# Half of the value weights asked for later, and the values computed and evicted by halves, in a transformer layer kernel

### Which function is being tuned?

```python
# per sequence: x is 2048 x 1024; 16 heads of 64; window of 128 keys back
xn = layernorm(x)
g = xn @ Wg.T + bg                     # "genes", 1024 x 1024 weights
v = xn @ Wv.T + bv                     # "values", 1024 x 1024 weights
corr = ((g_i . g_j / (|g_i| |g_j| + 1e-8)) * mask + 1) / 2
denom = mean_j(corr) + 0.5
fitness = 1 / (denom * sum_i(1 / denom))
attn = softmax(corr * fitness where mask, else -1e10)
x = x + (attn @ v) @ Wo.T + bo
y = square(relu(layernorm(x) @ W_fc.T)) @ W_proj.T
out = x + (spikes of 5 steps of a leaky integrator driven by y) / 5
```

### Which lines change?

The second half of the value weights is asked for only when the fifth tile of x has landed. The halves of the values move by one half: step 3 holds half 0 of tile 0, steps 4 to 9 hold half 1 of tile t - 4 and half 0 of tile t - 3, and step 10 holds half 1 of tile 6; from step 11 on nothing moves. ScalarE evicts each half of the values (128x512) for itself, where it evicted both (128x1024) at once, up to tile 13. The semaphores count halves accordingly.

```diff
--- before.py
+++ after.py
@@ -277,14 +277,9 @@
 
     def values_at(t):
 
-
-        if t in (2, 3):
-            return [(0, t - 2)]
-        if t < 2:
-            return []
         if t < 10:
-            return [(t - 3, 0), (t - 3, 1)]
-        return [(t - 4, 0), (t - 4, 1)] if t > 10 else []
+            return [(v, nh) for v, nh in ((t - 4, 1), (t - 3, 0)) if v >= 0]
+        return [(6, 1)] if t == 10 else [(t - 4, 0), (t - 4, 1)]
 
     def wait_turned(engine, t, second):
 
@@ -380,7 +375,7 @@
             sp.dma_start(out=xtd[tt, :, :], in_=xt2[tt % 2][:]).then_inc(s_xst[tt % 2], 16)
 
 
-        sp.wait_ge(s_V, NT - 2)
+        sp.wait_ge(s_V, 2 * NT - 4)
         sp.wait_ge(s_inv, NT)
         for t in range(NT - 3, NT):
             wait_turned(sp, t, False)
@@ -430,8 +425,10 @@
         gp.wait_ge(s_bd, 16)
         gp.wait_ge(s_x[0], 32)
         gp.wait_ge(s_x[1], 32)
-        for nh in range(2):
-            load_cols(wv_sb, wvT, nh, s_wv[nh])
+        load_cols(wv_sb, wvT, 0, s_wv[0])
+
+        gp.wait_ge(s_x[0], 48)
+        load_cols(wv_sb, wvT, 1, s_wv[1])
         def load_wfc(k):
             dst = wfcA[:, 4096 * k:4096 * (k + 1)] if k < 4 else wfcB[:, 4096 * (k - 4):4096 * (k - 3)]
             gp.dma_start(out=dst, in_=wfcT[128 * k:128 * (k + 1), :]).then_inc(s_wfc, 16)
@@ -499,13 +496,13 @@
             for nh in halves:
                 if v == 0 and nh == 0:
                     te.wait_ge(s_bb, 1)
-                elif v < NT - 3 and nh == 0:
-                    te.wait_ge(s_vev, v)
+                elif 0 < v < NT - 3:
+                    te.wait_ge(s_vev, 2 * v - 1 + nh)
                 elif v == NT - 3 and nh == 0:
 
                     te.wait_ge(s_cv, 2)
-                elif v == NT - 2 and nh == 0:
-                    te.wait_ge(s_vev, NT - 2)
+                elif v == NT - 2:
+                    te.wait_ge(s_vev, 2 * NT - 5 + nh)
                 elif v == NT - 1:
                     te.wait_ge(s_vh, nh + 1)
                 if v == 0:
@@ -514,10 +511,7 @@
                     mm = te.matmul(bank(value_bank(v) + nh), xnT[v % NX][:, 128 * k:128 * k + 128],
                                    wv_sb[:, 1024 * k + 512 * nh:1024 * k + 512 * nh + 512],
                                    start=(k == 0), stop=(k == NC - 1))
-                if v >= NT - 2:
-                    mm.then_inc(s_Vh, 1)
-                elif nh == 1:
-                    mm.then_inc(s_V, 1)
+                mm.then_inc(s_Vh if v >= NT - 2 else s_V, 1)
 
         def genes(t, nh):
             if nh == 0:
@@ -734,9 +728,9 @@
                 if d > 0:
                     te.wait_ge(s_ln, d)
                 else:
-                    te.wait_ge(s_vev, NT - 3)
+                    te.wait_ge(s_vev, 2 * NT - 6)
                 if d == 1:
-                    te.wait_ge(s_vev, NT - 2)
+                    te.wait_ge(s_vev, 2 * NT - 4)
                 weigh(d, "ones", bank(5), s_den)
                 if d > 0:
                     te.wait_ge(s_pv, d)
@@ -838,7 +832,7 @@
             ve.wait_ge(s_cm, nh + 1)
             if nh == 0:
 
-                ve.wait_ge(s_V, NT - 5)
+                ve.wait_ge(s_V, 2 * NT - 10)
             ve.tensor_tensor(cvec[:, 512 * nh:512 * nh + 512], bank(nh),
                              bo_sb[:, 512 * nh:512 * nh + 512], ALU.add).then_inc(s_cv, 1)
 
@@ -900,7 +894,7 @@
                 q = d - 1
                 g = q // 4
                 if q == 0:
-                    ve.wait_ge(s_V, NT - 2)
+                    ve.wait_ge(s_V, 2 * NT - 4)
                 elif q == 4:
                     ve.wait_ge(s_Vh, 4)
                 ve.wait_ge(s_rec, q + 1)
@@ -995,12 +989,13 @@
         def out_x(t):
             sc.wait_ge(s_trx, t + 1)
             if t >= NX:
-                sc.wait_ge(s_V, t - NX + 1)
+                sc.wait_ge(s_V, 2 * (t - NX + 1))
             sc.activation(xnT[t % NX][:], psT[0][:], AF.Identity).then_inc(s_xT, 1)
 
-        def out_v(v):
-            sc.wait_ge(s_V, v + 1)
-            sc.activation(vtile(v), bank(value_bank(v), 2), AF.Identity).then_inc(s_vev, 1)
+        def out_v(v, nh):
+            sc.wait_ge(s_V, 2 * v + nh + 1)
+            sc.activation(vtile(v)[:, 512 * nh:512 * nh + 512], bank(value_bank(v) + nh),
+                          AF.Identity).then_inc(s_vev, 1)
 
         def normed(t):
             sc.wait_ge(s_nm, t + 1)
@@ -1056,10 +1051,10 @@
             else:
                 inverse(t - 1)
             for v, nh in values_at(t):
-                if nh == 1:
-                    out_v(v)
+                out_v(v, nh)
         inverse(NT - 1)
-        out_v(NT - 4)
+        out_v(NT - 4, 0)
+        out_v(NT - 4, 1)
 
         def exps(u):
             sc.wait_ge(s_S, u + 1)
@@ -1081,7 +1076,8 @@
                 exps(2 * d)
                 exps(2 * d + 1)
             if d == 0:
-                out_v(NT - 3)
+                out_v(NT - 3, 0)
+                out_v(NT - 3, 1)
             if 0 < d <= ND:
                 q = d - 1
                 sc.wait_ge(s_den, q + 1)
```

### What did one profiled run look like?

How to read it: one execution, slowest core, us unless ns; L and a number is a source line. 1 busy time by engine, 2 the same in 40 slices (tenths; PEclk the granted TensorE clock), 3 DMA queues, 4 the chain that set the end, 5 groups by cost and what they waited for, 6 DMA issues and landing times.

```text
span 769.4 us, 12698 instructions; the slowest of 8 cores (766.3 to 769.4 us)
## 1 busy us (share of the span) xinstructions
PE 713.3 (93%) x4225; PEld 341.4 (44%) x4292; DVE 469.3 (61%) x734; ACT 276.6 (36%) x464; POOL 46.7 (6%) x44
## 2 busy tenths in 40 slices
PE   3489999988988889989999999999999999999996
PEld 1234444435555545434444444444444444444442
DVE  1579999858988887543246643165743265643457
ACT  3346666448788877333100133100233000332000
POOL 1013223120000000000000000000000000000000
PEclk9899999999999999999999999999999999999998
DMA  8698997376789959999412200122200023100031
GB/s 157 116 215 153 175 185 145 69 119 144 166 180 202 219 180 181 228 202 192 120 55 68 77 21 0 55 65 76 80 1 1 1 80 84 56 1 0 15 96 55
DMA packets 62912, 81.45 MB, mean 106 GB/s; under 512 B 36737, under 2 KB 41217, under 8 KB 61826
## 3 DMA queue, kind: packets, MB, share of 16 engines
q1 hardware_dynamic: 52226, 57.58, 27.5%
q0 software_dynamic: 10624, 23.07, 21.5%
HBM read 75.39 MB, written 19.92 MB: 124 GB/s over the span
## 4 chain that ended last, share of the span: by engine, by line
PE 75%; DVE 9%; issue 6%; DMA 5%; ACT 5%; DVEq 0%; ACTq 0%; SPq 0%; POOLq 0%
PE ps L668 28%; PE ps L692 27%; PE ps L514 5%; PE ps L530 5%; ACT e L1071 3%; PE ps L716 3%; DMA wg_sb<-wgT 2%; DMA x2d<-x 2%; PE psT L488 2%; DVE cnt L959 1%; PE ps L636 1%; DMA xa<-xin 1%; DVE st L760 1%; DVE pvT L910 1%; DVE x L897 1%
## 5 line engine op out<-in xcount | busy, mean ns | idle before, releaser
L1077 ACT ACTIVATE frb<-ps 128x512 f32<-128x512 f32 x128 | 76.4, 597 | 314.4 <-PE ps L668 297.7
L882 DVE TENSOR_TENSOR hA<-frb 128x512 bf16<-128x512 f32 x96 | 64.7, 690 | 79.6 <-ACT frb L1077 79.6
L959 DVE SCALAR_TENSOR_TENSOR cnt<-ps,cnt 128x512 bf16<-128x512 f32 x128 | 88.6, 692 | 15.8 <-DVE cnt L954 5.4
L692 PE MATMUL ps<-wpB,hA 128*128 128x512 bf16 x374 | 84.8, 379 | 0.5
L954 DVE TENSOR_SCALAR cnt<-ps 128x512 bf16<-128x512 f32 x32 | 22.0, 688 | 93.9 <-PE ps L692 93.9
L530 PE MATMUL ps<-wg_sb,xnT 128*128 128x512 bf16 x251 | 60.6, 394 | 7.7 <-ACT xnT L999 5.2
L668 PE MATMUL ps<-xT2a,wfcB 128*128 128x512 bf16 x254 | 66.3, 383 | 0.1
L668 PE MATMUL ps<-xT2a,wfcA 128*128 128x512 bf16 x252 | 65.7, 382 | 0.4 <-issue 0.2
L668 PE MATMUL ps<-xT2b,wfcA 128*128 128x512 bf16 x256 | 65.7, 379 | 0.0
L668 PE MATMUL ps<-xT2b,wfcB 128*128 128x512 bf16 x256 | 65.7, 379 | 0.0
L1071 ACT ACTIVATE e<-ps 128x1024 bf16<-128x1024 f32 (+1 forms) x64 | 60.2, 994 | 6.4 <-PE ps L618 6.3
(11 more groups left out here) (97 smaller groups left out, 932.9 us busy)
## 6 DMA issues: line engine op xcount, KB each, us to landing
xa<-xin SPq DMA_DIRECT2D x16, 512.0 KB, 5.2
xr<-xin SPq DMA_DIRECT2D x16, 512.0 KB, 8.0
x2d<-x SPq DMA_DIRECT2D x16, 512.0 KB, 9.5
x2r<-x2d SPq DMA_DIRECT2D x16, 512.0 KB, 4.2
out<-ob SPq DMA_DIRECT2D x32, 256.0 KB, 2.0
wfcA<-wfcT POOLq DMA_DIRECT2D x4, 1024.0 KB, 12.8
wfcB<-wfcT POOLq DMA_DIRECT2D x4, 1024.0 KB, 13.9
xtd<-xt SPq DMA_DIRECT2D x12, 256.0 KB, 9.7
```

The source lines that it names most:

```text
L692: mm = te.matmul(bank(y0 + nh), hid(f)[:, 128 * tti:128 * tti + 128], wproj(f, nh), start=(f == 0), stop=(f == NF - 1))
L882: ve.tensor_tensor(hid(f), frb[F % 3][:], frb[F % 3][:], ALU.mult).then_inc(s_h, 1)
L959: op = ve.scalar_tensor_tensor(cnt[(n + k) % 2][:], y, TH[k], cnt[(n + k - 1) % 2][:], ALU.is_gt, ALU.add)
L1077: sc.activation(frb[F % 3][:], bank(FB[F % 4]), AF.Relu).then_inc(s_r, 1)
```

### What were the times without the change?

| | |
|---|---|
| time, median of 3 runs | 772.4 us (771.99 to 772.48) |
| the profiled execution: time, span of its slowest core (core 6) | 770.87 us, 769.4 us |
| spans of the other cores | 766.3 to 767.9 us |
| TensorE, VectorE, ScalarE, GpSimd busy, share of the span | 93%, 61%, 36%, 6% |
| TensorE busy from 40 to 50 us | 8.18 us |
| TensorE busy from 50 to 60 us, from 60 to 70 us | 9.02 us, 9.66 us |
| TensorE busy in each 10 us from 70 to 110 us, and from 120 to 160 us | 9.95 us |
| TensorE busy from 110 to 120 us | 8.92 us |
| granted TensorE clock at 30 to 35, 35 to 40, 40 to 45 us, then | 0.61, 0.50, 0.86, 1.00 |
| chain that ended last: TensorE, VectorE, DMA, ScalarE | 75%, 9%, 5%, 5% |

### What did the forecast say?

The prediction took VectorE to bound 45 to 60 us and TensorE the time from 60 us on, both paying for the fifth tile of x. Gains of 2.2 - 0.7 + 0.6 = 2.1 us gave 770.3 us, between 768.6 and 772.3.

### Faster or slower?

New time over old: 0.9970, so close to no change.

The changed kernel takes 770.4 us (median of 11 runs) where the kernel before, timed beside it, takes 772.4 us (median of 11). The ratio is 0.9970, with a 95% interval of 0.9959 to 0.9981: 0.30% faster, or 2.3 us with an interval of 1.5 to 3.2 us. Repeated in a later series, the ratio was 0.9966 (0.9953 to 0.9979). The medians, here and in the experiments, are of all runs, also of those in the chip's slower state (3 of the 11 of the changed kernel, 2 of the 11 of the kernel before), where ratios and intervals leave these out. The profiled execution took 769.27 us.

A forecast was written before the change was run, and what follows sets the result against it.

The forecast's parts named there:

- The first term: VectorE's idle time before the fifth tile of x: somewhat over half of 3.92 us gained, 2.2 us.
- The second term: TensorE in step 10: a half of the values, some 1.7 us, replaces 1.03 us idle, losing 0.7 us.
- The third term: Attention's first step: tile 13's first half evicted while TensorE computes the second, gaining perhaps 0.6 us of a 1.04 us wait.
- a mild way to the other side: The seventh tile of x, asked for behind the transposing DMAs at 51.4 us, takes back part of the gain.
- The strongest way to the other side: Second half of the value weights lands at 62.8 us, TensorE wants it about 59: 3.8 us wait, 774.1 us.

### Why was the prediction right, and where its terms were off?

The prediction was 770.3 us, between 768.6 and 772.3; the measured time is 770.4 us, against 772.4 us before. The mechanism was right. That the numbers agree within 0.1 us is in part luck: two terms of the sum were off by some 0.3 us each in the kernel's favour, and a loss of 0.7 to 0.9 us was left out.

**What makes the kernel faster is the late request for the second half of the value weights, through the fifth tile of x.** With both halves of the weights asked for early again and all else of the change kept, the kernel took 771.56 us beside 771.37 us for the kernel before (ratio 1.0002, 0.9991 to 1.0013): the gain was gone. With the late request kept and only tile 13 evicted whole again, it took 770.41 us in the same series, 1.0 us faster than before by the ratio; the rest of the 2 us shows only where tile 13 is evicted by halves too. In the kernel before VectorE sits idle for 3.75 us (mean of eight cores) until the fifth tile has landed and starts on it 8.9 us after its request; in the changed kernel the idle time is 1.97 us, and 0.83 us in a second profiled execution. That the value weights are what holds the tile up was shown with both halves asked for behind it: the tile landed 3.7 to 4.8 us after its request, against 7.9 to 9.6 us in the kernel before, and nobody waited. The Trainium skill, page "DMA: Bandwidth & Descriptors", section "Queues, rings and completion order", says that each DMA engine takes turns between the queues that it has work for, a packet at a time; by that rule a tile on SyncE's queue shares the engines with the weights on GpSimd's queue for as long as both are in flight, and these landing times agree.

**The first term, 2.2 us from the fifth tile, had the right size where the tile is used, and not at the end of the stage.** It was reasoned that the first half still shares with the tile until about 41 us, so only part of the idle time would go. VectorE starts on the tile 1.95 us earlier on the mean core (the mean of the eight) in one execution and 2.20 us in the other, counted from the one trace of the kernel before (44.81 us); counted from the two runs that ask for both halves early (44.23 and 44.32 us), it is 1.4 to 1.7 us. And it is a mean: in the first, five cores still waited 0.4 to 2.2 us, core 2 not at all, and cores 0 and 6 waited 4.1 and 4.8 us, as long as ever. On these two the first half of the weights was still in flight until 43.9 and 44.2 us, and on the others until 35.8 to 41.8 us; on them the tile took 9.1 and 9.8 us to land, and 5.0 to 7.3 us on the others. So where the first half is slow, moving the second alone doesn't free the tile. Not all of the gain was kept. From that start to the end of the stage the changed kernel takes 1.2 to 1.4 us more, of which step 10 explains 0.4, and the stage ends 0.7 to 0.8 us earlier.

**The second term, 0.7 us lost in step 10, was too large: it is 0.37 us.** The prediction took some 1.7 us for the half tile less the 1.03 us of idle time in two waits. With both halves of the weights asked for early, where nothing else moves, the stage takes 0.37 us longer on six cores of eight. In the changed kernel TensorE's way from one window sum to the next is 6.49 us there against 6.11, 0.38 us longer. The step that was off is the reading of the two waits. The idle time in a row's brackets begins where the last matmul ends, 0.38 us after its start, but a next one could have started 0.22 us after it. Counted from start to start the two pauses were 0.72 and 0.63 us, 1.35 us together, and the half tile takes 1.72 us: 0.37 us is left.

**The third term, 0.6 us from tile 13 evicted by halves, was too small in the trace.** The wait of 1.04 us before the values of tile 14 is gone and those values start 0.90 us sooner after the end of the stage, on the mean core. The evictions by halves alone gave the mean core 0.50 ± 0.37 us and the slowest core nothing that can be measured (ratio 1.0004); with tile 13 alone evicted whole again, the ratio was 0.9987 in place of 0.9966 to 0.9970, which were measured in other series.

**What the sum left out is a loss of 0.7 to 0.9 us on the mean core behind the fifth tile** (1.2 to 1.4 us, less 0.5 us that undisturbed cores of the changed kernel show). It has two parts. The seventh tile of x was named as a mild way to the other side, and it happens: on core 4 it is asked for at 47.50 us and VectorE waits 1.83 us for it until 59.30 us. Without the second half's transfer no core waits for it and the stretch is 0.4 to 0.5 us shorter (116.43 us on the mean core), though the kernel's ratio was no lower (0.9972). The other part wasn't thought of: TensorE runs the genes of step 2 at the granted clock of 0.50, 1.2 GHz, after idle times of 2.66, 4.02 and 1.37 us on core 0, and on two cores of the first execution it is they that VectorE waits for once the tile is early, for 1.82 us on core 2.

**The strongest way to the other side did not happen.** The second half, asked for at 41 to 45 us, was feared to take 20.3 us again and to land at 62.8 us. It lands within at most 16.2 us of its request on every core of two profiled executions, and TensorE waited for it on none of them. The likely reason, worked out and not tested by a run, is that it no longer stands behind the first half in GpSimd's queue: the old 20.3 us, asked for 0.9 us behind the first half, held most of the 12.0 us of that one. What happens when the fear comes true is seen with both halves asked for late: there TensorE waited 5.31 us for the first half, and the kernel was 0.35% slower than before.

**What stays open.** The mean core of the changed kernel gained 2.38 ± 0.66 us in timed executions, while its traces account for 1.3 to 1.6 us up to the first feed-forward matmul. One trace per run is a coarse measure: the run with tile 13 evicted whole has its first feed-forward matmul at 302.05 us on the mean core, 0.6 us earlier than the changed kernel, and yet gained only 1.09 ± 0.35 us in timed executions. Whether the rest is chance or a gain that a single profiled execution per run doesn't show can't be said.

### What carries over to other kernels?

A large load that isn't wanted yet costs something when a small one that is wanted now shares the DMA engines with it: ask for it behind the small one's landing, but no more of it than the later small ones leave room for (one half later, with tile 13 evicted whole, gained 1.0 us; both halves later cost 2.4 us). When the time is that of the slowest of eight cores, read a wait on all of them: the slowest core of the changed kernel waited for the fifth tile as long as before. A consumer that reuses one half of a buffer can start after half of its eviction, which took away a wait of 0.8 to 1.0 us before the values of tile 14; by itself that gave the slowest core nothing that can be measured.

### What did the runs show of the hardware that had not been expected?

**The same idle time lowers TensorE's clock on one core and not on another.** In all kernels and on all cores TensorE waits 2.29 us for VectorE at some 330 to 337 us. Cores 6 and 2 of the kernel before, windows of 1 us; the columns are the window and its length, busy time of PE, PEld, DVE, ACT and POOL, then granted clock, DMA share and GB/s:

```profile
333.00:334.00 1.00, 0.00 (x0) 0.00 (x0) 1.00 (x2) 0.00 (x0) 0.00 (x0) 1.00 1.13 199
334.00:335.00 1.00, 0.63 (x9) 0.57 (x10) 0.83 (x2) 0.00 (x0) 0.00 (x0) 0.95 1.09 158
335.00:336.00 1.00, 0.78 (x3) 0.30 (x3) 0.89 (x3) 0.88 (x1) 0.00 (x0) 0.50 0.99 131
336.00:337.00 1.00, 1.00 (x4) 0.44 (x3) 0.00 (x0) 0.15 (x1) 0.00 (x0) 0.50 1.10 131
337.00:338.00 1.00, 1.00 (x4) 0.29 (x2) 0.00 (x0) 0.00 (x0) 0.00 (x0) 0.50 1.06 154
338.00:339.00 1.00, 1.00 (x5) 0.44 (x4) 0.00 (x0) 0.52 (x1) 0.00 (x0) 0.84 1.05 152
```

```profile
333.00:334.00 1.00, 1.00 (x11) 0.73 (x12) 0.99 (x2) 0.25 (x1) 0.00 (x0) 1.00 1.01 125
334.00:335.00 1.00, 1.00 (x7) 0.45 (x5) 0.51 (x2) 0.77 (x1) 0.00 (x0) 1.00 1.05 106
335.00:336.00 1.00, 1.00 (x6) 0.43 (x5) 0.00 (x0) 0.53 (x1) 0.00 (x0) 1.00 0.99 150
```

Core 6 falls to 0.50, the lower of the two levels (1.2 GHz), for some 3.5 us and core 2 keeps 1.00. From the first feed-forward matmul to the first of the second matrix it takes 69.9 us on a core with the dip and 68.2 us on one without. Of the 64 cores of the eight profiled executions, 34 had it, between two and seven in each, and in all eight the slowest core was one of them. So 1.7 us, nearly as much as this whole change, fall on some cores and not on others. That may be why a difference of 0.5 us on the mean core may not show in the slowest core's time. The Trainium skill, page "TensorE: Matmul & The Clock Gate", section "What's actually happening", says that the gate passes all pulses or half of them by how busy the engine has lately been; both levels are seen here, and no row read here tells beforehand which cores the idle time tips.

**The same 512 KB of x took 3.7 to 14.9 us from issue to landing, by what was in flight beside it**: 3.7 to 4.8 us for the fifth tile with no value weights in flight, 7.9 to 9.6 us beside both halves, and 14.9 us for the seventh tile (core 0 with both halves asked for late, issued at 46.55 us) beside both halves and the transposing transfers, one of whose issues then took 8.87 us where 1.23 us is usual.
